# The first block of the last norm in two pieces of two tiles each

## What was changed

The unit of the last norm's loads, sums, statistics, finish and stores becomes a piece. The first block is two pieces, tiles 0 and 1, then tiles 2 and 3; each other block is one piece. Each piece has its own load semaphore, pair of PSUM banks and turn in the two sets of buffers, so the later blocks take the next bank pair and the other set. The first block's loads are four of half the size in place of two, its store is two of half the size.

```diff
+PIECES = [(0, 0, 2), (0, 2, QSUB)] + [(n, 0, len(tiles_of(n))) for n in range(1, NQ)]
+
+def piece_tiles(i):
+    n, lo, hi = PIECES[i]
+    return tiles_of(n)[lo:hi]
...
-        y_in = [sem(f"y_in{n}") for n in range(NQ)]
+        y_in = [sem(f"y_in{i}") for i in range(len(PIECES))]
...
+            def piece_rows(i):
+                n, lo, hi = PIECES[i]
+                return [(rows, slice(max(sub.start, lo), min(sub.stop, hi)), sub.start, width)
+                        for rows, sub, width in block_rows(n) if sub.start < hi and sub.stop > lo]
+
-            for n in range(NQ):
+            for i in range(len(PIECES)):
+                n = PIECES[i][0]
                 for k in range(TOPK):
-                    for rows, sub, width in block_rows(n):
-                        load(y_tok[n][0:width, QSUB * k + sub.start:QSUB * k + sub.stop, :],
-                             y_dram[k * T + rows.start:k * T + rows.stop, :].rearrange("(p s) c -> p s c", p=width),
-                             y_in[n])
+                    for rows, own, first, width in piece_rows(i):
+                        src = y_dram[k * T + rows.start:k * T + rows.stop, :].rearrange("(p s) c -> p s c", p=width)
+                        load(y_tok[n][0:width, QSUB * k + own.start:QSUB * k + own.stop, :],
+                             src[:, own.start - first:own.stop - first, :], y_in[i])
...
-            for n in range(NQ):
-                sp.wait_ge(y_done, n + 1)
+            for i in range(len(PIECES)):
+                n = PIECES[i][0]
+                sp.wait_ge(y_done, i + 1)
...
-                if n >= 4:
-                    pe.wait_ge(scaled, n - 3)
-                for t in tiles_of(n):
-                    s = t % QSUB
-                    o = bank[sum_bank(n) + s // 2][:, C * (s % 2):C * (s % 2) + C]
+                if i >= 4:
+                    pe.wait_ge(scaled, i - 3)
+                for t in piece_tiles(i):
+                    at = t - piece_tiles(i).start
+                    o = bank[sum_bank(i) + at // 2][:, C * (at % 2):C * (at % 2) + C]
...
-            for n in range(NQ):
+            for n in range(len(PIECES)):
                 sum_statistics(n)
                 shifts(n)
                 if n >= 1:
                     finish(n - 1)
-            finish(NQ - 1)
+            finish(len(PIECES) - 1)
```

More of the change, by code:

```diff
@@ L486, in block_rows @@
                 return parts
-            for n in range(NQ):
+            def piece_rows(i):
[4 more added lines that the diff above has]
+                n = PIECES[i][0]
                 for k in range(TOPK):
-                    for rows, sub, width in block_rows(n):
-                        load(y_tok[n][0:width, QSUB * k + sub.start:QSUB * k + sub.stop, :],
-                             y_dram[k * T + rows.start:k * T + rows.stop, :].rearrange("(p s) c -> p s c", p=width),
-                             y_in[n])
+                    for rows, own, first, width in piece_rows(i):
+                        src = y_dram[k * T + rows.start:k * T + rows.stop, :].rearrange("(p s) c -> p s c", p=width)
+                        load(y_tok[n][0:width, QSUB * k + own.start:QSUB * k + own.stop, :],
+                             src[:, own.start - first:own.stop - first, :], y_in[i])
             stored = 0
-            for n in range(NQ):
-                sp.wait_ge(y_done, n + 1)
-                for rows, sub, width in block_rows(n):
-                    load(out[rows, :].rearrange("(p s) c -> p s c", p=width),
-                         h2b[0:width, QSUB * n + sub.start:QSUB * n + sub.stop, :], y_stored)
+            for i in range(len(PIECES)):
+                n = PIECES[i][0]
+                sp.wait_ge(y_done, i + 1)
+                for rows, own, first, width in piece_rows(i):
+                    dst = out[rows, :].rearrange("(p s) c -> p s c", p=width)
+                    load(dst[:, own.start - first:own.stop - first, :],
+                         h2b[0:width, QSUB * n + own.start:QSUB * n + own.stop, :], y_stored)
                     stored += 16
@@ L846, in _ @@
             up(NSLOT - 1, pe.value_load(at_b[0:1, NSLOT - 1:NSLOT], min_val=0, max_val=2 * E - 2))
-            for n in range(NQ):
+            for i in range(len(PIECES)):
+                n = PIECES[i][0]
                 parts = 1 if (QSUB * n + QSUB) * QT <= T else 2
-                pe.wait_ge(y_in[n], 16 * TOPK * parts)
-                if n == 0:
+                pe.wait_ge(y_in[i], 16 * TOPK * parts)
+                if i == 0:
                     pe.wait_ge(xs_hi, NSLOT)
@@ L854, in _ @@
                     pe.wait_ge(diag_done, QTILE)
-                if n == 1:
+                if i == 1:
                     pe.wait_ge(z_done, NSLOT)
-                if n == 2:
+                if i == 2:
                     pe.wait_ge(slot_out, NSLOT)
-                if n == 3:
+                if i == 3:
                     pe.wait_ge(pos_read, NQ)
                     pe.wait_ge(plan, 1)
-                if n >= 4:
-                    pe.wait_ge(scaled, n - 3)
-                for t in tiles_of(n):
-                    s = t % QSUB
-                    o = bank[sum_bank(n) + s // 2][:, C * (s % 2):C * (s % 2) + C]
+                if i >= 4:
[3 more added lines that the diff above has]
+                    o = bank[sum_bank(i) + at // 2][:, C * (at % 2):C * (at % 2) + C]
                     mm(o, ident[:], x2[0][:, t, 1:XW], start=True, stop=False)
                     for k in range(TOPK):
-                        last = mm(o, diag[:, t, k, :], y_tok[n][:, QSUB * k + s, :], start=False, stop=(k == TOPK - 1))
+                        last = mm(o, diag[:, t, k, :], y_tok[n][:, QSUB * k + t % QSUB, :], start=False, stop=(k == TOPK - 1))
                 last.then_inc(y_mm, 1)
@@ L1032, in _ @@
             fn(sum_k[:, 0:1], eps, ACT.Sqrt)
-            for n in range(NQ):
-                subs = len(tiles_of(n))
+            for n in range(len(PIECES)):
+                subs = len(piece_tiles(n))
                 act.wait_ge(mv_done, n + 1)
@@ L1409, in sum_statistics @@
             def sum_statistics(n):
-                subs = range(len(tiles_of(n)))
+                subs = range(len(piece_tiles(n)))
                 dve.wait_ge(y_mm, n + 1)
@@ L1422, in finish @@
             def finish(n):
-                tiles = tiles_of(n)
+                tiles = piece_tiles(n)
                 y, h = y_raw[n % 2][:, 0:len(tiles), :], h2b[:, tiles.start:tiles.stop, :]
@@ L1430, in shifts @@
             def shifts(n):
-                subs, u = len(tiles_of(n)), n % 2
+                subs, u = len(piece_tiles(n)), n % 2
                 dve.wait_ge(std_done, n + 1)
```

## The computation

```python
h = h + _L0_attn_ref(_layernorm(h), ...)
h = h + _L0_ffn_ref(_layernorm(h), ...)
# in _L0_ffn_ref, with x the normed h:
topv, topi = jax.lax.top_k(routing, TOP_K)
...
moe_out = jnp.einsum('bseh,bse->bsh', expert_out, sparse)
return _layer_norm(x + moe_out, gamma, beta)
```

## The kernel as it stood

| | us |
|---|---|
| median of 3 runs | 549.59 |
| lowest, highest | 548.65, 552.01 |
| the profiled execution's own time | 548.97 |
| its span | 547.2 |
| TensorE busy | 455.2 (83%) |
| VectorE busy | 391.0 (71%) |
| ScalarE busy | 323.8 (59%) |

### One profiled run, no edit

One profiled execution on the slowest core, in us unless ns is written; L12 is line 12 of the kernel. 1 busy time (PEld: TensorE's weight loads), 2 busy tenths in 40 slices (PEclk: granted clock), 3 DMA queues, 4 the chain that ended last, 5 costly groups with the idle time before them and its releaser, 6 DMA issues.

```text
span 547.2 us, 12498 instructions
## 1 busy us (share of the span) xinstructions
PE 455.2 (83%) x4006; PEld 362.3 (66%) x4006; DVE 391.0 (71%) x1330; ACT 323.8 (59%) x1142; POOL 197.2 (36%) x248
## 2 busy tenths in 40 slices
PE   6969886989999999999999965555338999995593
PEld 3445444778787878787878754332128999995592
DVE  3375627878999999999999866565546787773077
ACT  0215557989898989898989731110117777753043
POOL 6023542111213131313131525876722666667000
PEclk9989997999999999999999997665559999999598
DMA  8402796999895969595950003322232444432822
GB/s 286 114 2 80 190 237 197 216 257 290 147 278 119 290 112 293 108 293 105 264 184 2 3 30 101 102 88 79 73 80 79 134 137 126 141 111 76 292 92 102
DMA packets 63844, 80.87 MB, mean 148 GB/s; under 512 B 8744, under 2 KB 55390, under 8 KB 63582
## 3 DMA queue, kind: packets, MB, share of 16 engines
q1 hardware_dynamic: 58212, 69.78, 49.8%
q0 software_dynamic: 5568, 10.30, 5.4%
HBM read 37.15 MB, written 38.28 MB: 138 GB/s over the span
## 4 chain that ended last, share of the span: by engine, by line
PE 46%; DVE 22%; issue 9%; POOL 7%; DMA 6%; DVEq 4%; SPq 3%; ACT 2%; POOLq 0%; ACTq 0%
PE bank L747 5%; PE bank L513 3%; SPq L375 3%; DVE x_lo L1381 3%; DVE area_d L1188 3%; PE bank L706 3%; DVEq L1373 3%; PE bank L623 3%; POOL area_b L1476 3%; PE bank L668 2%; DMA qk_parts<-area_b 2%; PE bank L673 2%; PE bank L684 2%; PE bank L709 2%; PE bank L733 2%
## 5 line engine op out<-in xcount | busy, mean ns | idle before, releaser
L920 ACT ACTIVATE area_d<-bank,neg_max 128x177 f32<-128x177 f32 x288 | 117.1, 419 | 21.9 <-DVE neg_max L1171 20.0
L1188 DVE SCALAR_TENSOR_TENSOR area_d<-area_d,rsum,late 128x177 f32<-128x177 f32 x288 | 105.0, 419 | 0.2
L1511 POOL TENSOR_TENSOR rsum_rep<-rsum,one 128x256 f32<-128x256 f32 x48 | 29.4, 612 | 178.7 <-DVE rsum L1197 162.4
L1549 POOL DMA_INDIRECT y_tokens<-area_c,dest_i x60 | 57.5, 959 | 48.8 <-DVE area_c L1393 38.7
L920 ACT ACTIVATION_READ_ACCUMULATOR area_d<-bank,neg_max 128x1 f32 x288 | 61.5, 214 | 0.0
L1537 POOL DMA_INDIRECT x_slots<-x,row_i x46 | 46.3, 1006 | 21.1 <-issue 12.4
L1176 DVE TENSOR_REDUCE neg_max<-bank 128x2 f32<-128x354 f32 x96 | 47.6, 495 | 0.0
L927 ACT ACTIVATE area_d<-bank 128x369 f32<-128x369 f32 x96 | 46.0, 479 | 2.7 <-PE bank L691 2.0
L832 PE MATMUL bank<-w_up,area_c 128*128 x240 | 44.8, 330 | 0.4 <-ACT area_c L1003 0.4
L1374 DVE CAST slot_w<-wd 128x768 fp32r x30 | 28.6, 953 | 21.4 <-issue 17.3
L821 PE MATMUL bank<-x_hi,slot_w 128*128 128x256 f32 x180 | 42.5, 312 | 0.6 <-DVE x_lo L1381 0.6
(11 more groups left out here) (193 smaller groups left out, 1258.5 us busy)
## 6 DMA issues: line engine op xcount, KB each, us to landing
x_slots<-area_c SPq DMA_DIRECT2D x27, 675.5 KB, 7.7
area_a<-qk_parts SPq DMA_DIRECT2D x64, 138.4 KB, 4.6
area_a<-qk_parts SPq DMA_DIRECT2D x64, 132.8 KB, 4.8
qk_parts<-area_b SPq DMA_DIRECT2D x18, 354.0 KB, 4.4
x_rows<-x_slots SPq DMA_DIRECT2D x30, 193.0 KB, 2.5
area_c<-y_tokens SPq DMA_DIRECT2D x8, 384.0 KB, 6.3
area_a<-in_x_patch SPq DMA_DIRECT2D x6, 392.0 KB, 4.9
hn_b<-area_h SPq DMA_DIRECT2D x16, 144.0 KB, 7.1
```

Of the source, the lines that this page charges most:

```text
L920: ins = fn(e1[k % 2][:, w, :], src[w], ACT.Exp, bias=neg_max[k % 2][:, w:w + 1], accum_out=sum1[k % 2][:, w:w + 1])
L1188: ins = v.scalar_tensor_tensor(out=att[k % 2][:, at:at + N], in0=e1[k % 2][:, w, :], scalar=rsum1[k % 2][:, w:w + 1], in1=mask[:], op0=ALU ...
L1549: pool.indirect_dma_start(out=y_dram[:, :], out_offset=bass.IndirectOffsetOnAxis(ap=dest_i[:, i, h:h + 1], axis=0), in_=y_slot[i % YBUF][: ...
```

## Expected

The prediction took the end as a chain of first-block loads, TensorE's sums of two blocks, then VectorE's pace. Earlier start 0.8 plus VectorE 0.2 gave 1.0 us off 549.59, hence 548.6 us, range 547.2 to 549.9.

## Timing with the edit

Change in run time: -0.55%.

| | before | after |
|---|---|---|
| median, 20 runs each | 549.87 us | 547.07 us |
| lowest, highest | 546.96, 552.85 | 544.66, 550.27 |
| the profiled execution's own time | 548.97 | 546.53 |
| its span | 547.2 | 544.7 |

The ratio after to before is 0.9945, 95% interval 0.9926 to 0.9965: about 3.0 us faster, 1.9 to 4.1; the medians differ by 2.8. The forecast was 548.6 us, 1.0 us faster, with a range from 547.2 to 549.9.

What follows compares the result with a forecast made beforehand.

Steps and rivals of the forecast that it cites:

- a smaller gain from VectorE: At the first block, half the gamma and beta work moves into VectorE's idle time; 0.2 us of the sum.
- its term for the earlier start: At the last norm's first block, TensorE starts about 1.0 us earlier after waiting for half the bytes; taken as 0.8 us.
- the low stretch of about 6.1 us moves along with the start: TensorE's lower-clock stretch at the last norm shifts with its start, so the whole 1.0 us arrives at 523.06.
- the rise stays where it was: At the last norm the clock rises at the same moment as before, so half the earlier start arrives, 0.5 us.
- the 0.2 us of the forecast: VectorE's next step shrinks by about 0.9 us, but TensorE's third block then ends last, so only about 0.2 us counts.
- The added statistics, load and store instructions: Two loads, one store and a second round of statistics were said to have room in idle time.
- the second half land while TensorE still sums the first: At the first block, the second half of the loads was said to land during TensorE's sums of the first half.
- The strongest way to a slower kernel: First block's halves land no sooner or leave a gap; low clock 3 us longer costs 1.5 us: 551.1 us; no own chance.

## Afterwards

### Why the size was wrong

**The main cause, outright.** The change is faster because half of the first block's loads lets TensorE start sooner in a stretch in which the end waits for TensorE. From the issue of the last scatter to TensorE's first sum it took 6.51 to 6.61 us in three traces of the kernel before and 5.25 to 5.34 us in four of the changed kernel: 1.25 us sooner. With the start held until both halves were there and every other part of the change left in, the kernel took 549.90 us, ratio to before 1.0015: no gain, with a start that came 0.9 us later than in the kernel before. With the loads alone in halves and VectorE's work whole, it took 547.55 us, ratio 0.9964: most of it.

**The term that failed.** The forecast had the path right (an earlier start of TensorE, and a smaller gain from VectorE), but its term for the earlier start was too small: 0.8 us, where the second block's statistics came 1.27 us sooner after the last scatter in the mean of the traces, and 2.3 us sooner in the first pair (one trace of each kernel). The forecast took the start to be 1.0 us sooner, which measured 1.25. It then chose between two cases for the clock: the low stretch of about 6.1 us moves along with the start (1.0 us), or the rise stays where it was (0.5 us). It had read the 6.1 off one trace and took it as the kernel's own. But the clock rose 6.2, 3.9 and 3.8 us after TensorE's start in three traces of the kernel before, and 4.0, 5.2, 4.0 and 5.3 in four of the changed kernel. That spread alone moves the end by up to 1.2 us, since the sums of a tile took 1.92 us before the rise and 0.97 after it, and the forecast had given the clock only a choice between 0.5 and 1.0 us. In the first pair the rise moved from 518.1 to 514.7 us while the start moved by 1.14; the other 2.2 us of that move came on top as 1.1, and the second block was done 2.26 us sooner. In a second pair the clock rose at the same moment, 516.6 or 516.7 us, in both kernels though the starts were 1.2 us apart, and from the scatter on the changed kernel was only 0.86 us faster, near the forecast. In the mean of these traces the low stretch was 4.6 us in both kernels, so that the clock gave nothing on balance: the stretch from the last scatter to the end is 41.04 us in the mean of three before and 39.60 in the mean of four after, 1.4 us less, of which 1.25 are the earlier start and 0.2 the pieces on VectorE.

Where the rise fell was not mere chance. Over nine traces it came 10.24 us after the clock's last fall where TensorE started 5.1 to 6.4 us after that fall, and 13.65 us after it where TensorE started 7.4 to 9.7 us after it. The fall itself came anywhere from 2.1 to 5.3 us after the last expert matmul, and that no forecast from one trace could know.

The Trainium skill, in "TensorE: Matmul & The Clock Gate", section "What's actually happening", says of the chip's watch on the engine's activity that it is "free-running — it doesn't reset when your kernel starts", so that the moment of the rise depends on where the first matmul falls in it. The traces agree: in three traces whose clock had fallen at 504.4 or 504.5 us, starts at 511.90 and 513.23 us had their rise at 518.1, and a start at 510.76 had it at 514.7. The Trainium skill gives there a scatter of plus or minus 500 ns; here the rise came from 3.8 to 6.2 us after the start, and the measurement decides.

**What the times say.** Against the kernel before, the first 20 runs of the changed kernel gave -3.0 us (-4.1 to -1.9), a second set -0.9 us (-2.5 to +0.7), and two groups of a third set -2.3 and -3.5 us. Differences of the means of the three sets, each against all runs of before beside it, are -3.0 with a standard error of 0.5, -0.6 with 0.6 and -2.2 with 0.5. Weighted by their errors they give -2.1 us. They differ by more than these errors allow, so the error of that mean is nearer 0.7 than the 0.3 of the weighting. So the gain is real, but its long-run size is known only as some 1 to 3 us. The traces account for 1.4 of it. The rest is not settled: the part of the kernel ahead, which the change doesn't touch, put out its last scatter anywhere from 503.2 to 506.7 us in eleven traces, and that alone can move a median of a few runs by as much.

**What held.** VectorE has idle time at the first block, so half of its finish is done early, and TensorE then ends the wait for the third block: 4.09 us from the second block's statistics to the third's before, 3.90 after, the 0.2 us of the forecast. It is there in every trace: from the second block's statistics to the end it took 24.06 to 24.14 us with VectorE's work whole and 23.90 to 23.95 in pieces. The added statistics, load and store instructions cost nothing that shows.

**What the forecast left out.** It had the second half land while TensorE still sums the first, at no price. At the low clock it does, but in the kernel with the start held TensorE had the two halves together only 7.48 us after the last scatter, against 6.51 to 6.61 for the whole block. With TensorE kept busy through its wait, so that the clock was high throughout, the kernel before took 546.61 us and the changed one 547.64, 2.6 and 2.7 us below before by their ratios, 0.9953 and 0.9950: the split was then worth nothing in the times and 0.5 us in the traces, because TensorE, twice as fast, waited for the second half (until 513.23 us) and for the second block (until 515.65). So most of the gain of the change is bound to the low clock at the start of the last norm.

**The other side.** The strongest way to a slower kernel was a gap after the second tile that leaves the clock low for 3 us more. No trace of the changed kernel had such a gap: a pair of tiles at the low clock takes some 3.8 us, and the second half was there about 2.2 us after the first (7.48 against 5.25 to 5.34 us after the last scatter).

### What to carry to other kernels

When TensorE wakes from a wait at the low clock, what an earlier start is worth hangs on where the clock's rise falls: here a start some 1.3 us sooner brought the second block 0.75 us sooner in one pair of traces and 2.3 in another. Read that place from several traces before it goes into a sum; one trace shows one draw. To learn what a change does behind a noisy stretch, measure from the last event that it can't touch, and split that span at the engine's start and at the point where the next engine takes over: for each kernel, the wait before the start, the work net of the clock, and the rest then agreed between traces to 0.1 us, where the medians moved by whole microseconds. If the cost is the low clock, ask first whether filling the wait with idle sums buys the same, as 30 of them did here, 2.6 us without a split.

### What was not expected of the hardware

- The time from TensorE's start to the clock's rise varied from 3.8 to 6.2 us over nine traces, within one and the same kernel too (3.8, 3.9 and 6.2). From the clock's last fall it took only two values: 10.24 us in four traces and 13.65 or 13.66 in five, the longer one where TensorE had started later after the fall.
- A block of 768 KB read as four loads of 192 KB, in runs of half the length, was there for TensorE about 1 us later after the last scatter than as two loads of 384 KB (7.48 us with the start held and 7.74 with the extra sums, against 6.51 to 6.64). Whether the shorter runs, the larger number of loads or something else sets that was not tried.
- With 30 extra sums of 9.8 us in the wait, the granted clock stayed at 1.00 until the sums of the last norm were done, over waits of 2.11 and 0.78 us.
